# A Vision Block on Eight Cores: Attention in a New Order, With the State-Space Tower Fed From Step One

## The edit

The early parameters are loaded ahead of the pixels. Folded weights and v of step one's chunks 0 to 2 are made before the pixels are complete. Scores of both steps are computed before v of step two and before any probability is spread; each step has its own buffer of probabilities. The PSUM slots are given out by one list of uses, `slot_uses`, which also yields the waits. q's bias is added by ScalarE (`bias_q`) instead of VectorE. Step one is finished first; the tower's first operations (`tower_first(k)`) stand between those of step two's weighing, on all three engines. ScalarE's copy of the expert weights to half precision is cut in four and made in the last round of scans.

```diff
-    {"square": 4, "root": 4},
+    {"high_weights": (0, 1, 2, 3), "square": 4, "root": 4},
...
-    folds, fold_cols, late_folds = core.bank(2), core.bank(3), qb[:, T:]
+    folds, fold_cols, late_folds = core.bank(4), core.bank(5), qb[:, T:]
...
+    def uses(kind, s, *chunks):
+        return [(kind, s, c) for c in chunks]
+
+    slot_uses = (uses("v", 0, 0, 1, 2) + uses("k", 0, 0, 1, 2, 3) + uses("v", 0, 3) + uses("k", 1, 0, 1, 2, 3)
+                 + [use for c in range(KCH) for use in (("p", 0, c), ("v", 1, c))] + uses("p", 1, 0, 1, 2, 3))
+    slot_freed = {"v": "v_out", "k": "kq", "p": "av"}
+
+    def slot_of(kind, s, c):
+        return slot[slot_uses.index((kind, s, c)) % 2]
+
+    def slot_before(kind, s, c):
+
+        at = slot_uses.index((kind, s, c)) - 2
+        return None if at < 0 else (S(slot_freed[slot_uses[at][0]]), KCH * slot_uses[at][1] + slot_uses[at][2] + 1)
...
+            sp.dma_start(core.pack[:, 0:EARLY], params[:, 0:EARLY]).then_inc(S("params_in"), 16)
             load_pixels(0)
-            sp.dma_start(core.pack[:, 0:EARLY], params[:, 0:EARLY]).then_inc(S("params_in"), 16)
             load_pixels(1)
...
+            mean(1, 1)
+            weigh_prob(0)
+            weigh_prob(1)
+            halve_early(1, 0)
+            halve_early(1, 1)
             tower_gpsimd(pool, core, t, tower_sem)
...
+            def bias_q(s):
+                act.wait_ge(S("q_scaled"), s + 1)
+                act.wait_ge(S("folded"), 1)
+                if s > 0:
+                    act.wait_ge(S("kq"), KCH * s)
+                act.activation(q, qb[:, 0:T], ACT.Identity, bias=q_bias).then_inc(S("q_out"), 1)
+
+            tower_first, tower_rest = tower_scalar(act, core, t, tower_sem)
             act.preload_act_table_set("natural_log_exp_and_others")
-            for c in range(KCH):
-                pre_x(0, c)
+            pre_x(0, 0)
+            pre_x(0, 1)
+            pre_x(0, 2)
+            v_out(0, 0)
+            pre_x(0, 3)
+            v_out(0, 1)
             pre_rf(0)
+            v_out(0, 2)
             pre_q_square(0)
             pre_q_rstd(0)
+            bias_q(0)
             pre_x_square(0)
-            pre_x_rstd(0, 0)
             base(0)
             act.wait_ge(S("late_params_in"), 64)
             act.activation(core.neg_a[:, 0:SP], p("f_alog"), ACT.Exp)
             act.activation(core.neg_a[:, SP:2 * SP], p("b_alog"), ACT.Exp).then_inc(S("a_exp"), 1)
-            schedule(step)
-            tower_scalar(act, core, t, tower_sem)
+            pre_x_rstd(0, 0)
+            pre_x(1, 0)
+            pre_rf(1)
+            base(1)
+            pre_x(1, 1)
+            v_out(0, 3)
+            pre_q_square(1)
+            pre_q_rstd(1)
+            bias_q(1)
+            pre_x(1, 2)
+            pre_x(1, 3)
+            exp(0)
+            pre_x_square(1)
+            prob_high(0)
+            pre_x_rstd(1, 1)
+            exp(1)
+            for c in range(KCH):
+                v_out(1, c)
+            tower_first(0)
+            prob_high(1)
+            tower_first(1)
+            tower_rest()
...
-                dve.tensor_tensor(q, qb[:, 0:T], q_rstd, ALU.mult).then_inc(S("q_scaled"), 1)
-                dve.wait_ge(S("q_scaled"), s + 1)
-                dve.wait_ge(S("folded"), 1)
-                dve.tensor_scalar(q, q, q_bias, None, ALU.add).then_inc(S("q_out"), 1)
+                dve.tensor_tensor(qb[:, 0:T], qb[:, 0:T], q_rstd, ALU.mult).then_inc(S("q_scaled"), 1)
...
+            def sum_exp(s):
+                dve.wait_ge(S("s_exp"), s + 1)
+                dve.tensor_reduce(den, prob[s].rearrange("p (n t) -> p t n", n=N), AX.X, ALU.add).then_inc(S("s_den"), 1)
+                dve.wait_ge(S("s_den"), s + 1)
+                if s > 0:
+                    dve.wait_ge(S("prob"), s)
+                dve.reciprocal(rden, den).then_inc(S("inv_den"), 1)
...
             tower_first, tower_rest = tower_vector(dve, core, t, tower_sem)
-            mean_first()
             scale_weights()
             fold()
+            fold_out_bias()
+            mean_first()
             pre_q_var(0)
-            fold_out_bias()
             pre_q(0)
-            schedule(step)
+            weigh_k(0, 0)
+            weigh_k(0, 1)
+            pre_x(0, 0)
+            weigh_k(0, 2)
+            weigh_k(0, 3)
+            pre_q_var(1)
+            pre_q(1)
+            centre_scores(0)
+            weigh_k(1, 0)
+            weigh_k(1, 1)
+            sum_exp(0)
+            weigh_k(1, 2)
+            pre_x(1, 1)
+            weigh_k(1, 3)
+            fold_late()
+            split_prob(0)
+            centre_scores(1)
+            for c in range(KCH):
+                weigh_v(0, c)
+            for i in range(4):
+                halve_v(0, v[0], i)
+            finish(0)
+            sum_exp(1)
+            tower_first(0)
+            split_prob(1)
+            weigh_v(1, 0)
+            weigh_v(1, 1)
+            tower_first(1)
+            weigh_v(1, 2)
+            weigh_v(1, 3)
+            tower_first(2)
+            halve_last(1, v[1])
+            tower_first(3)
+            for i in range(1, 4):
+                halve_v(1, v[1], i)
+            finish(1)
             tower_rest()
...
             fold()
+            project_v(0, 0)
+            fold_out_bias()
+            project_v(0, 1)
+            project_v(0, 2)
             pre_q(0)
-            fold_out_bias()
-            schedule(step)
+            pre_sum(0, 0)
+            project_k(0, 0)
+            project_k(0, 1)
+            pre_sum_squares(0)
+            project_k(0, 2)
+            project_k(0, 3)
+            project_v(0, 3)
+            sum_scores(0)
+            pre_q(1)
+            project_k(1, 0)
+            project_k(1, 1)
+            pre_sum(1, 1)
+            project_k(1, 2)
+            pre_sum_squares(1)
+            project_k(1, 3)
+            fold_late()
+            sum_scores(1)
+            for c in range(KCH):
+                spread_prob(0, c)
+                project_v(1, c)
+            finish(0)
+            tower_first(0)
+            tower_first(1)
+            tower_first(2)
+            spread_prob(1, 0)
+            spread_prob(1, 1)
+            tower_first(3)
+            spread_prob(1, 2)
+            spread_prob(1, 3)
+            tower_first(4)
+            finish(1)
             tower_rest()
...
         if k == 3:
             project_xi(0, "dtp")
+        if k == 4:
+            project_xi(0, "b")
+            project_xi(0, "c")
 
     def rest():
         centre(1)
-        project_xi(0, "b")
-        project_xi(0, "c")
         variance(1)
         project_in(0, "z")
...
+        if r == 0:
+            part_high(r)
         plain(r, "b", t.bm[r % 2], t.b_bank[r])
-        part_high(r)
+        if r > 0:
+            part_high(r)
         plain(r, "c", t.cm[r % 2], t.low_bank)
         part_middle(r)
 
-    act.wait_ge(core.weights_in, 48)
-    act.activation(t.w_high, core.w_raw[:, :], ACT.Copy).then_inc(S("w_split"), 1)
-    square(0)
-    inverse_root(0)
-    act.preload_act_table_set("silu_and_others")
-    silu_xi(0)
-    act.preload_act_table_set("natural_log_exp_and_others")
-    softplus(0)
-    square(1)
-    split(0)
-    inverse_root(1)
-    for r in range(4):
-        for k in range(PAIRS):
-            decay(r, k)
-            at = ACT_AT[r]
-            if k == at.get("square"):
-                square(r + 1)
-            if k == at.get("root"):
-                inverse_root(r + 1)
-            if k == at.get("silu"):
+    def high_weights(i, n):
+        cols = slice(i * 2 * EXPERTS * HID // n, (i + 1) * 2 * EXPERTS * HID // n)
+        act.wait_ge(core.weights_in, 48)
+        act.activation(t.w_high[:, cols], core.w_raw[:, cols], ACT.Copy).then_inc(S("w_high"), 1)
+
+    def first(k):
+
+        if k == 0:
+            square(0)
+            inverse_root(0)
+            act.preload_act_table_set("silu_and_others")
+            silu_xi(0)
+            act.preload_act_table_set("natural_log_exp_and_others")
+        if k == 1:
+            softplus(0)
+            split(0)
+            square(1)
+            inverse_root(1)
...
-        pool.wait_ge(S("w_split"), 1)
+        pool.wait_ge(S("w_high"), i + 1)
...
-    def first():
-        scale(0)
+    def first(k):
+
+        if k == 0:
+            scale(0)
+        if k == 1:
+            add_dt(0)
+            times_xi(0)
+        if k == 2:
+            part_rest(0)
+        if k == 3:
+            part_low(0)
 
     def rest():
-        add_dt(0)
-        times_xi(0)
-        part_rest(0)
-        part_low(0)
         scale(1)
         convolve()
...
```

More of the change, by code:

```diff
@@ L167, in attention_and_tower @@
     rstd = [core.take(CH) for _ in range(2)]
-    prob = core.take(CH)
+    prob = [core.take(CH) for _ in range(STEPS)]
     gain = core.take(CH)
@@ L241, in mean, with weigh_prob, halve_early @@
                 pool.tensor_tensor(rf, mean_t[:, 0:T], mean_t[:, T:2 * T], ALU.add).then_inc(S("rf_sum"), 1)
```

(114 more changed lines are left out.)

108 lines of the change are left out of this document (18 added, 90 removed).

## What the kernel has to compute

```python
# tokens: q from the mean of a patch, k and v from its n = 16 pixels
reduce_feats = x.mean((3, 5)).reshape(b, c, hw).transpose(0, 2, 1)
q = _ln(reduce_feats, ln_q_w, ln_q_b) @ Wq.T
kv = _ln(unf, ln_kv_w, ln_kv_b) @ Wkv.T
attn = jax.nn.softmax(jnp.einsum('bhpd,bhpnd->bhpn', q * scale, k), axis=-1)
aggre = jnp.einsum('bhpn,bhpnd->bhpd', attn, v)
h = reduce_feats + aggre @ proj_w.T + proj_b
# tower: one direction of the scan (a second one runs on the flipped, normed output)
xi, z = jnp.split(x @ in_w.T + in_b, 2, axis=-1)
xi = jax.nn.silu(xi)
proj = xi @ xp_w.T + xp_b
dt = jax.nn.softplus(proj[..., :DI_] + dt_b)
h_state = h_state * jnp.exp(dt * A) + dt * B * xi          # over the tokens
y = (sum over n of h_state * C + xi * D_skip) * jax.nn.silu(z)
# experts
dispatch = top-2 softmax of x @ gate_w, over 16 experts
hidden = jax.nn.silu(x @ w1) * (x @ w2)
out = sum over experts of dispatch * (hidden @ w3)
```

## Where the time went without the edit

| what | value |
|---|---|
| time, median of 3 runs | 316.12 us (313.34 to 317.38) |
| time of the profiled execution | 317.79 us |
| its span on the slowest core (core 5) | 315.9 us (cores: 307.2 to 315.9) |
| VectorE busy | 237.2 us (75%) |
| TensorE busy | 221.5 us (70%) |
| ScalarE busy | 148.8 us (47%) |
| GpSimd busy | 120.1 us (38%) |
| mean granted TensorE clock, core 5 | 0.830 of full |

### One profiled run, no edit

How to read it: one execution, slowest core, us unless ns; L and a number is a source line. 1 busy time by engine, 2 the same in 40 slices (tenths; PEclk the granted TensorE clock), 3 DMA queues, 4 the chain that set the end, 5 groups by cost and what they waited for, 6 DMA issues and landing times.

```text
span 315.9 us, 2745 instructions; the slowest of 8 cores (307.2 to 315.9 us)
## 1 busy us (share of the span) xinstructions
PE 221.5 (70%) x868; PEld 76.9 (24%) x868; DVE 237.2 (75%) x269; ACT 148.8 (47%) x220; POOL 120.1 (38%) x68
## 2 busy tenths in 40 slices
PE   0098996976366447396837794749335999899993
PEld 0072342422124212023201240113000233233331
DVE  0646639778895596999997799876998566997773
ACT  1511593331667269774963667454302147533330
POOL 0027014005030065987499528989746000000000
PEclk9999999895689967767966788595555799999998
DMA  6999400000001996799069912992000000000000
GB/s 134 332 283 330 184 0 0 1 0 0 1 2 42 191 238 162 168 214 215 0 156 184 239 38 66 216 271 63 0 0 0 0 2 1 0 2 17 0 2 19
DMA packets 9487, 29.80 MB, mean 94 GB/s; under 512 B 1056, under 2 KB 3200, under 8 KB 9088
## 3 DMA queue, kind: packets, MB, share of 16 engines
q1 hardware_dynamic: 9472, 29.62, 37.6%
HBM read 26.74 MB, written 1.31 MB: 89 GB/s over the span
## 4 chain that ended last, share of the span: by engine, by line
PE 36%; DVE 32%; issue 11%; ACT 8%; DMA 6%; POOL 3%; SPq 1%; DVEq 1%; ACTq 0%; POOLq 0%
DVE psum L1256 8%; DVE arena L1264 7%; PE psum L598 5%; PE psum L910 5%; PE psum L894 5%; PE psum L895 4%; DMA arena<-dt_rows 3%; PE psum L828 3%; DMA arena<-in_xin 3%; PE psum L902 3%; PE psum L851 3%; DVE arena L457 3%; POOL arena L1204 2%; DVE arena L418 2%; PE psum L546 2%
## 5 line engine op out<-in xcount | busy, mean ns | idle before, releaser
L1204 POOL TENSOR_TENSOR arena<-arena 128x1024 f32<-128x1024 f32 (+1 forms) x36 | 75.5, 2112 | 44.5 <-DVE arena L1264 43.1
L1264 DVE TENSOR_TENSOR_SCAN arena<-arena,psum 128x1024 f32<-128x1024 f32 (+1 forms) x36 | 73.3, 2047 | 9.4 <-ACT arena L1098 4.9
L1098 ACT ACTIVATE arena<-arena,neg_a 128x510 f32<-128x510 f32 x64 | 41.8, 709 | 28.0 <-DMA arena<-dt_rows 26.3
L1256 DVE TENSOR_TENSOR psum<-psum,arena 128x1024 f32<-128x1024 f32 x32 | 38.9, 1216 | 3.8 <-PE psum L828 2.9
L832 PE MATMUL psum<-arena,rsel 96*128 96x512 bf16 x48 | 19.5, 497 | 25.3 <-DVE arena L1264 19.1
L1129 ACT ACTIVATE arena<-psum 128x512 f32<-128x512 f32 x32 | 18.8, 597 | 36.8 <-PE psum L895 36.8
L851 PE MATMUL psum<-arena,pack 128*32 128x512 f32 x128 | 25.6, 885 | 12.3 <-POOL arena L1204 12.3
L1381 DVE TENSOR_TENSOR arena<-psum,arena 128x512 f32<-128x512 f32 x32 | 22.0, 688 | 11.5 <-ACT arena L1129 8.6
L894 PE MATMUL psum<-arena 128*128 128x512 f16 x64 | 25.5, 398 | 3.1 <-DVE arena L1264 3.1
L895 PE MATMUL psum<-arena 128*128 128x512 f16 x64 | 25.3, 395 | 0.0
L1386 DVE TENSOR_TENSOR arena<-psum,arena 128x512 f32<-128x512 f32 x32 | 22.1, 689 | 2.4
(11 more groups left out here) (175 smaller groups left out, 341.0 us busy)
## 6 DMA issues: line engine op xcount, KB each, us to landing
arena<-dt_rows SPq DMA_DIRECT2D x32, 512.0 KB, 7.5
arena<-in_xin SPq DMA_DIRECT2D x8, 512.0 KB, 11.1
w_raw<-in_wmoe SPq DMA_DIRECT2D x1, 2048.0 KB, 23.6
arena<-arena SPq DMA_DIRECT2D x12, 128.0 KB, 6.9
pack<-in_params SPq DMA_DIRECT2D x1, 1178.0 KB, 17.5
sel<-in_ffn SPq DMA_DIRECT2D x1, 1056.0 KB, 24.3
dt_rows<-arena SPq DMA_DIRECT2D x4, 256.0 KB, 2.0
w<-in_w SPq DMA_DIRECT2D x1, 512.0 KB, 25.2
```

The costliest lines, as they stand in the source:

```text
L1098: act.activation(by_seq(wide(t.decay, n, 1))[:, :, 1:T], by_seq(wide(t.landing, n, 1))[:, :, 1:T], ACT.Exp, scale=core.neg_a[:, at:at + 1] ...
L1204: pool.tensor_tensor(part, part, t.cm[r % 2].unsqueeze(1).to_broadcast([128, w, WIDE]), ALU.mult).then_inc(S("ch"), w)
L1256: dve.tensor_tensor(pair, pair, t.bm[r % 2].unsqueeze(1).to_broadcast([128, 2, WIDE]), ALU.mult).then_inc(S("inject"), 2)
L1264: dve.tensor_tensor_scan(wide(t.state, n, w), wide(t.decay, n, w), wide(t.dx_bank, n, w), 0.0, ALU.mult, ALU.add)\
```

## Measured

Slower: a run takes 1.8% more time than it did.

The changed kernel takes 321.45 us (median of 4 runs, 321.35 to 321.88), the kernel before 316.7 us (4 runs, 313.34 to 317.38): a ratio of 1.018 with a 95% interval of 1.013 to 1.024. It is slower by about 4.8 us; a gain of 9 was forecast. The profiled execution took 321.47 us, with a span of 319.7 us on its slowest core (core 3).

A forecast was written before the change was run, and what follows sets the result against it. No engine was taken as full; a zigzag of VectorE, TensorE and ScalarE before the scans set the end. Earlier scores, moved copy, early dt and shorter landing waits summed to 8 to 10.5 us; 316.1 less 9 gave 307, range 301 to 314.

The forecast's parts named there:

- the opening brings the first scores 3 us earlier: Opening: q's bias add (3.90 us) leaves VectorE, loads swap (1.5 us delay); step one's scores, scaled at 37.7 us, about 3 earlier.
- the 3.61 us weight copy leaves ScalarE's path to the tower: ScalarE, between step two's probabilities and the tower: the 3.61 us expert-weight copy moves to the last run, cut in four.
- dt is made near 84 us instead of 97, from step one alone: Hand-over to the tower, the larger move: dt's addition, at 96.95 us behind step two's weighing, comes near 84 us.
- step two's output near 93 us and the first injection near 99: Before the scans: step two's output near 93 us, first injection about 99 instead of 105.08, first scan 100 to 101.
- the new waits: Sums of exponentials and step one's halving ahead of step two's split, two table loads ahead of its rounding; some gain lost.
- the wait for dt's landings goes, and the fourth scan comes sooner behind the first: Scans: dt lands some 13 us earlier, the wait mostly goes, and the fourth scan starts near 111 instead of 121.55 us.
- The other side: Last 70 us: TensorE's clock falling from 0.96 to 0.78 would add 15 us, about 322 us in all; slower given 0.06.

## Review

### Why the prediction was wrong

**What was forecast and measured.** The forecast was 307 us (301 to 314) from 316.1, a gain of 9. The kernel took 321.45 us against 316.7, ratio 1.018 (1.013 to 1.024).

**The main cause.** The tower's first operations for step one were put between step two's operations on three engines that each run in program order, so step two's output comes about 7 us later (100.4 to 103.4 us over the cores, 93.1 to 96.2 before), and the first injection of the scans (VectorE's first product for them), which stands behind step two's normalization and projection, comes 5 to 7 us later (109.3 to 112.2, before 103.9 to 105.6). With that interleaving alone undone on the three engines, and the rest of the change left in, the kernel took 315.05 us, 6.4 less, with step two's output at 92.5 to 96.5 us, and was level with the kernel before (ratio 0.998, 0.994 to 1.002).

**The second half of the same cause, TensorE's clock.** The interleaving makes step two wait for a chain with many small TensorE products, in a stretch, 76 to 92 us, where TensorE idles between short bursts and its granted clock is down to 0.50 to 0.61 over the cores (0.61 to 0.74 before), mostly the lower level, 1.2 GHz. Its products take nearly twice as long there (2.07 us against 1.13 for the tower's first projection). The Trainium skill, TensorE: Matmul & The Clock Gate, Part 1, says that the throttled state is the default and activity releases it; the trace agrees, since with 66 unused matmuls in TensorE's waits the granted clock of 76 to 92 us was 1.00. That kernel, with the interleaving kept, took 317.27 us, 4.2 less than the changed one. With the interleaving undone the clock there was low too (0.57 to 0.68), and the same filling gave nothing measurable (315.35 against 315.05 us). So the low clock is not made by this order alone, but its price shows only with it: interleaving costs 6.4 us at the low clock (321.45 - 315.05) and 1.9 at the filled one (317.27 - 315.35). As these times come from different chips, the ratios to the kernel before on the same chip are the better measure, and they say the same: 1.018 against 0.998, and 1.004 against 0.998. One limit: in the kernel with the interleaving undone the filling did not raise the clock from 92 us on, up to the injection.

**Step: the opening brings the first scores 3 us earlier. Wrong.** They were scaled at 37.7 to 40.6 us over the cores, before at 36.3 to 38.7. q's bias did fall from 3.90 to 0.47 us. But VectorE's sum for the pixel mean started at 14.12 us instead of 9.22, held by a small product that stood on TensorE behind v of the first chunk. TensorE's column sums, which had stood behind k's first products, now stood ahead of k and took, at a granted clock of 0.74 (22 to 26 us), 3.08 us where 1.92 had been. So k was first weighed at 26.70 us, no earlier than before (26.18). Then 2.4 us more were lost: the sums for the scores were done at 37.43 us, and VectorE scaled them at 40.64, since the preparation of step two's query stood ahead of them in its program order. From k's first weighing to the scaled scores it was 13.9 us on every core, before 11.5. The forecast took out the 3.90 us and counted 1.5 us for the loads, which leaves 2.4 and not 3, and did not follow the queue ahead of the mean nor the one ahead of the scaling.

**Step: the 3.61 us weight copy leaves ScalarE's path to the tower. Wrong.** In the kernel before, ScalarE finished that copy and then still sat idle for 4.99 us, until TensorE's first product of the tower came:

```profile
88.78 0.38 ACT L1025 ACTIVATE arena<-psum 128x256 f32<-128x256 f32 x1 [4.99 <-PE psum L789]
```

The idle time before the next instruction says that the copy was off the path. This was to be read before the result was known.

**Step: dt is made near 84 us instead of 97, from step one alone. Mis-sized.** dt's addition came at 93.72 us in the changed kernel's slowest core, 3.2 us earlier than before instead of 13. Step one's output, for which the forecast gives no time, came at 76.29 us, 10.4 us earlier than before (86.72), although its last weighings of 1.22 us each start 3.1 us apart (65.98 and 69.08 us): TensorE spreads step one's probabilities in turn with v of step two, and each v waits for ScalarE's copy of the last one. From step one's output to dt the tower's chain then took 17.4 us (76.29 to 93.72) where it had taken 10.2 (86.72 to 96.95), as its dt product stood behind two spreads of step two and its products ran at the lower clock.

**Step: step two's output near 93 us and the first injection near 99. Wrong, and the step on which the sum hung.** They came at 103.37 and 112.17 us in that core. The prediction did name the new waits, the two table loads and the sum of exponentials ahead of step two's split, and then booked them as a small loss. They were the path: step two's probabilities were ready at 81.58 us and were rounded at 85.17. With the sum of exponentials brought forward, and step two's probabilities rounded, split and first spread and weighed ahead of the tower's projection, the interleaving of the rest being kept, the kernel took 316.98 us, 4.5 less.

**Step: the wait for dt's landings goes, and the fourth scan comes sooner behind the first. Right in its size, but in part for another reason.** For each round of scans dt is saved to DRAM and landed again. In the kernel before, ScalarE's decays waited for these landings, 5.77 us ahead of the first scan and 2.99 us ahead of the third (core 5):

```profile
106.91 1.33 ACT L1098 ACTIVATE arena<-arena,neg_a 128x510 f32<-128x510 f32 x2 [5.77 <-DMA arena<-dt_rows]
...
114.33 1.33 ACT L1098 ACTIVATE arena<-arena,neg_a 128x510 f32<-128x510 f32 x2 [2.99 <-DMA arena<-dt_rows]
```

The fourth scan's decays came behind those and behind other work in ScalarE's queue. In the changed kernel first to fourth scan took 10.6 us (113.53 to 124.16) where it had taken 13.2 (108.33 to 121.55), and first injection to first scan 1.4 us instead of 3.2. These 4.5 us did not outweigh the 7.1 us by which the first injection was late. Nor are they all a gain of the early dt: it came only 3.2 us earlier, so by an estimate from these rows at least 1.3 us of them are there only because the late injection hid the landings. And the kernel with the interleaving undone has most of them too: over its cores 10.6 to 11.5 us from first to fourth scan (11.2 to 13.3 before) and 1.4 us from injection to scan, with dt added at 95.73 us.

**The other side.** The prediction saw the danger in the clock, but in the last 70 us, where it stayed at 0.96. It fell in the stretch that was rebuilt, 76 to 92 us, from 0.71 to 0.50 in the slowest cores compared. The time came out near the 322 us of that other side, but by another way.

**What stays open.** With the interleaving undone the kernel is as fast as before (0.998, 0.994 to 1.002), although step one's output comes about 10 us earlier (73.5 to 76.9 us, before 83.4 to 87.2). From the traces it is clear that step two's output is no earlier (92.5 to 96.5 us), as its sum of exponentials now stands behind step one's halving; that this is all was not tried by itself. Nor was the kernel before run with extra matmuls. And behind the fourth scan the cores of one kernel take 189 to 196 us to the end of their spans; the changed kernel had seven of eight cores near the long end (194.9 to 195.7 us, the slowest core before 194.4), and why is not shown, so about 1 us of its loss has no cause here.

### What to carry to other kernels

In this kernel, work that was ready early gained little while its consumer also waited for the late half, and it cost when it was put ahead of the late half in an in-order queue. So find first which of the two inputs the next stage's first instruction needs last, and keep that one's operations in front on every engine. The two changes that worked here, taking the late half's probabilities forward and keeping TensorE busy through its waits, made the interleaved kernel 1.2% faster than the kernel before (312.51 us, ratio 0.988, 0.982 to 0.993). How much of this the early start of the tower brings is not shown, as the extra matmuls were not tried in the kernel before. Before moving an instruction off an engine, look at the idle time before that engine's next one.

### What the runs showed of the hardware

TensorE's busy time in a stretch does not tell its clock: in 76 to 92 us TensorE was busy for 9.13 us in the kernel before and 9.16 us in the changed one, and the granted clock was 0.71 and 0.50 in these two cores. With half-precision matmuls in the waits it was 1.00; a batch of 18 of them took 4.05 us at that clock.

VectorE's addition of a column to 256 columns in SBUF took 3.90 and 2.33 us in the kernel before (3.39 to 4.65 and 2.33 to 2.34 us over the cores), and in core 5 it ended 0.15 us after a GpSimd operation that ran beside it, both times. Timeline of the kernel before, core 5:

```profile
21.40 4.53 POOL L233 TENSOR_TENSOR arena<-arena 128x2048 f32<-128x2048 f32 x1 [20.96 <-DMA arena<-in_xin]
...
22.18 3.90 DVE L418 TENSOR_SCALAR arena<-arena,cols 128x256 f32<-128x256 f32 x1
...
50.21 2.35 POOL L252 TENSOR_TENSOR arena<-arena 128x1024 f32<-128x1024 f32 x1 [1.82 <-DVE arena L515]
50.38 2.33 DVE L418 TENSOR_SCALAR arena<-arena,cols 128x256 f32<-128x256 f32 x1
```

The Trainium skill, GPSIMD Engine Reference, Specifications, says that GpSimd shares its SBUF interfaces with VectorE and contends with VectorE's operations in a two-port mode; these two rows agree with it (ends at 26.08 and 25.93 us, at 52.71 and 52.56); whether the addition ran in such a mode they do not tell, and no run here tried the same operation without GpSimd. The nearest row is a multiplication of the same kind over 512 columns at 101.63 us in this trace, with no GpSimd operation beside it: it took 0.49 us.

ScalarE's table load in the middle of a chain cost 1.28 us in the changed kernel (83.88 to 85.17, between a silu that ended at 83.87 and the rounding), with no gap seen on either side.
